# Two heads' sums of a perceiver block: transposes and VectorE additions in place of products with a folding matrix

**Profile.** The page is one execution under the profiler, slowest core; times in us unless marked ns, Lnnn a source line. Parts: engine busy times, 40 slices in busy tenths (PEclk is TensorE's granted clock), DMA queues, the critical chain, the costliest instruction groups (busy, mean ns, idle before and its releaser), DMA issues.

```text
span 1491.7 us, 43052 instructions
## 1 busy us (share of the span) xinstructions
PE 1466.5 (98%) x19476; PEld 990.4 (66%) x19476; DVE 1338.5 (90%) x1068; ACT 1142.4 (77%) x1360; POOL 38.9 (3%) x50
## 2 busy tenths in 40 slices
PE   8999899999999999999999999999999999999998
PEld 5575466666666666666666666666666678877787
DVE  3867999999999999999999999999999986685666
ACT  3456799999999999999999999999999954144211
POOL 1010400000000000000000000000000000000000
PEclk8999899999999999999999999999999999999999
DMA  9848230000000000003000000000000030230001
GB/s 352 301 142 240 59 81 2 2 2 2 2 2 2 2 2 2 2 2 108 2 2 2 2 2 2 2 2 2 2 2 2 2 106 1 60 111 0 0 1 57
DMA packets 39052, 62.53 MB, mean 42 GB/s; under 512 B 3346, under 2 KB 14674, under 8 KB 38482
## 3 DMA queue, kind: packets, MB, share of 16 engines
q1 hardware_dynamic: 38868, 59.76, 12.4%
HBM read 51.27 MB, written 2.10 MB: 36 GB/s over the span
## 4 chain that ended last, share of the span: by engine, by line
PE 87%; DVE 9%; ACT 2%; issue 1%; DMA 1%; PEldq 0%; SPq 0%; DVEq 0%; PEld 0%; ACTq 0%
PE psum L1672 29%; PE psum L1721 28%; PE psum L1466 11%; PE psum L1690 7%; PE psum L1507 4%; DVE arena L1175 3%; PE psum L1495 3%; DVE late_parts L928 1%; PE psum L1887 1%; PE psum L1889 1%; PE psum L1888 1%; ACT arena L698 1%; DVE bn L894 1%; DMA arena<-in_ctx_dram 1%; ACT arena L553 0%
## 5 line engine op out<-in xcount | busy, mean ns | idle before, releaser
L1175 DVE TENSOR_TENSOR arena<-arena 128x2048 bf16<-128x2048 f32 (+1 forms) x456 | 1010.8, 2287 | 9.1 <-ACT arena L698 8.8
L698 ACT ACTIVATE arena<-psum 128x1024 f32<-128x1024 f32 x1024 | 960.8, 1033 | 58.8 <-PE psum L1672 58.6
L1721 PEld LDWEIGHTS psum<-arena 128*128 128x128 bf16 x14560 | 566.2, 98 | 217.6 <-DVE arena L1175 5.2
L1672 PE MATMUL psum<-arena 98*128 98x512 f16 x2048 | 614.2, 381 | 4.5 <-ACT arena L698 3.0
L1721 PE MATMUL psum<-arena 128*128 128x65 f16 x14560 | 593.6, 193 | 0.3 <-DVE arena L1175 0.3
L1466 PE MATMUL psum<-late_parts 128*128 128x512 f32 x864 | 204.4, 392 | 2.4 <-DVE late_parts L928 2.4
L1672 PEld LDWEIGHTS psum<-arena 98*128 98x128 f16 x2048 | 130.8, 98 | 108.0 <-ACT arena L698 101.4
L1466 PEld LDWEIGHTS psum<-late_parts 128*128 128x128 f32 x864 | 160.6, 188 | 37.3 <-DVE late_parts L928 2.1
L1690 PE MATMUL psum<-arena,resid 128*33 128x512 f32 x448 | 118.8, 609 | 0.0
L944 DVE COPY arena<-psum 128x1024 f32<-128x1024 f32 x32 | 39.1, 1222 | 49.1 <-PE psum L1495 49.0
L864 ACT ACTIVATE arena<-psum 128x512 f32<-128x512 f32 x16 | 9.6, 598 | 89.5 <-PE psum L1466 89.4
(11 more groups left out here) (190 smaller groups left out, 667.5 us busy)
## 6 DMA issues: line engine op xcount, KB each, us to landing
arena<-in_ctx_dram SPq DMA_DIRECT2D x32, 1024.0 KB, 7.9
arena<-in_L_attn_w_qkv_dram SPq DMA_DIRECT2D x3, 1024.0 KB, 9.6
resid<-in_x_dram SPq DMA_DIRECT2D x4, 512.0 KB, 8.7
arena<-arena SPq DMA_DIRECT2D x8, 256.0 KB, 3.9
arena<-in_L_ffn_Wu_dram SPq DMA_DIRECT2D x8, 256.0 KB, 5.2
arena<-in_L_ffn_Wv_dram SPq DMA_DIRECT2D x8, 256.0 KB, 5.3
arena<-in_L_ffn_Wo_dram SPq DMA_DIRECT2D x2, 1024.0 KB, 8.9
out_dram<-resid SPq DMA_DIRECT2D x8, 256.0 KB, 2.2
```

The source lines that it names most:

```text
L698: nc.scalar.activation(place_of(g), psum[:, sl:sl + 2, :].rearrange("p a n -> p (a n)"), ACT.Exp, scale=SCALE).then_inc(s["exp_done"], 1)
L1175: nc.vector.tensor_tensor(prob_lo[:, first - 1:first - 1 + size].rearrange("p a n -> p (a n)"), both, hi, ALU.subtract).then_inc(s["lo_rea ...
L1672: last = nc.tensor.matmul(psum[:, 2 * (g % 2) + a, :], kparts[0:3 * DH + 2, first:first + P], qparts[0:3 * DH + 2, b * H + h, :], start=Tr ...
L1721: mm = nc.tensor.matmul(psum[:, 4 + n % 2, t * OC:(t + 1) * OC], lhs, v, start=first and a == 0 and t == 0 and part == 0, stop=False, skip ...
```

**Old kernel.**

| | before |
|---|---|
| time, median of 3 | 1491.64 us |
| the profiled execution's own time / its span | 1493.75 / 1491.70 us |
| TensorE matmul busy | 1466.5 us (98%) |
| VectorE busy | 1338.5 us (90%) |
| ScalarE busy | 1142.4 us (77%) |
| VectorE's splitting in the cross attention (L1175) | 456 operations, 1010.8 us |
| ScalarE's exponentials (L698) | 1024 operations, 960.8 us |
| products with the folding matrix (L1701) | 32 records in 4 groups, at 468, 694, 982 and 1200 us |
| ScalarE's idle time ahead of copy_whole (L730) / of copy_sums of head 14 (L716) | 2.1 us in 2 / 2.7 us in 2 |

**Reference program.**

```python
x = x + xattn(layernorm(x), ctx, ctx, w_q, w_kv, w_concat)     # x (2, 512, 512), ctx (2, 8192, 512)
x = x + linear_attn(layernorm(x), w_qkv, b_qkv, w_proj, b_proj)
x = x + ffn(layernorm(x), gate_w, Wu, Wv, Wo)                  # 8 experts, 2 per token

def xattn(q, kv, ...):                                         # kv and mem are the same context
    qh = (q @ w_q).reshape(B, L, 16, 32).transpose(0, 2, 1, 3)
    kvp = c @ w_kv
    k, v = kvp[..., :32], kvp[..., 32:]
    prob = softmax(einsum('bhid,bjd->bhij', qh, k) / sqrt(32))
    out = einsum('bhij,bjd->bhid', prob, v)
    return out.transpose(0, 2, 1, 3).reshape(B, L, D) @ w_concat
```

**Change tried.** The copied bank (now 98 rows of it) is turned back by four float32r transposes, which write the same PSUM bank (turn_whole). VectorE adds from there: for head 15 it copies the first half's 33 columns into `sums`, clears the columns of the low part and adds the second half; for head 14 it adds both halves to the split sums. These additions stand behind the third round after the head's last whole step, those of head 14 of the second batch behind the last steps. ScalarE copies head 14's split sums as those of any other head, and copy_whole is gone, as are the folding matrix and its three GpSimd operations.

```diff
     RESID_TILES = 124
+
+    WHOLE_ROWS = 3 * DH + 2
     ONE, LOW = DH, DH + 1
...
             ring_words = parts_of_arena("ring_words", {64: 32}, same)[64][:].rearrange("p (g t d) -> p g t d", g=4, t=4)
+        with ExitStack() as same:
+            whole_words = parts_of_arena("whole_words", {154: 2}, same)[154]
         late_parts = parts_of_arena("late_parts", {0: 8, 8: 8, 16: 8, 24: 8, 32: 8, 40: 8, 48: 8, 56: 16, 72: 8, 80: 8, 88: 8,
...
         WC_FROM, WC_EVERY = 12, 8
+
+        ADD_WHOLE = (STEPS + 2, 3)
         HEADS_FROM, HEADS_EVERY = 6, 5
...
                 step(nc.gpsimd.memset(lower[:, e, 0:e], 1.0))
-            step(nc.gpsimd.memset(fold[:], 0.0))
-            step(nc.gpsimd.tensor_copy(fold[0:DH + 1, 0:DH + 1], ident[0:DH + 1, 0:DH + 1]))
-            step(nc.gpsimd.tensor_copy(fold[2 * DH:3 * DH + 1, 0:DH + 1], ident[2 * DH:3 * DH + 1, 2 * DH:3 * DH + 1]))
             assert done[0] == CONSTS
...
                     act.wait_ge(s["wc_moved"], 16)
-                if h == MIXED:
-                    act.wait_ge(s["whole_folded"], 2 * b + 2)
-                else:
-                    act.wait_ge(s["prob_slot_free"], last_split[b, h] + 1 + NP)
+                act.wait_ge(s["prob_slot_free"], last_split[b, h] + 1 + NP)
                 nc.scalar.copy(sums[:, b * H + h].rearrange("p t c -> p (t c)"),
...
                     act.wait_ge(s["late_key_lo"], LATE_PARTS)
-                nc.scalar.copy(whole_out[0:3 * DH + 1], psum[0:3 * DH + 1, 6 + h % 2, :]).then_inc(s["whole_read"], 1)
-
-            def copy_whole(b):
-
-                act.wait_ge(s["whole_folded"], 2 * b + 1)
-                nc.scalar.copy(sums[:, b * H + WHOLE_HEAD].rearrange("p t c -> p (t c)"),
-                               psum[:, 6 + WHOLE_HEAD % 2, 0:LT * OC]).then_inc(s["whole_slot_free"], 1)
+                if (b, h) != (0, WHOLE_HEAD):
+                    act.wait_ge(s["whole_turned"], 2 * b + (h == MIXED))
+                nc.scalar.copy(whole_out[0:WHOLE_ROWS], psum[0:WHOLE_ROWS, 6 + h % 2, :]).then_inc(s["whole_read"], 1)
 
...
                 for b in range(B):
-                    for h in range(MIXED):
+                    for h in range(SPLIT):
                         if g == last_split[b, h] + NP:
...
                         read_whole(b, WHOLE_HEAD)
-                    if g == last_whole[b, WHOLE_HEAD] + 2 * NP:
-                        copy_whole(b)
                     if g == min(last_whole[b, MIXED] + NP, ALL_STEPS - 1):
                         read_whole(b, MIXED)
-                    if g == last_whole[b, MIXED] + 2 * NP:
-                        copy_sums(b, MIXED)
 
...
 
+            def add_whole(b, h):
+
+                dve.wait_ge(s["whole_turned"], 2 * b + 1 + (h == MIXED))
+                dve.wait_ge(s["out_slot_free"], 2 + b * SPLIT + (SPLIT if h == MIXED else 1))
+                both = psum[:, 6 + h % 2, :].rearrange("p (t c) -> p t c", t=LT)
+                to = sums[:, b * H + h, :, 0:DH + 1]
+                if h == MIXED:
+                    link(nc.vector.tensor_tensor(to, both[:, :, 0:DH + 1], to, ALU.add))
+                else:
+                    nc.vector.memset(sums[:, b * H + h, :, LOW:OC], 0.0)
+                    link(nc.vector.tensor_copy(to, both[:, :, 0:DH + 1]))
+                nc.vector.tensor_tensor(to, both[:, :, 2 * DH:3 * DH + 1], to, ALU.add).then_inc(s["whole_added"], 1)
+
             def reciprocals(b):
...
                 dve.wait_ge(s["out_slot_free"], 2 + (b + 1) * SPLIT)
-                dve.wait_ge(s["whole_slot_free"], b + 1)
+                dve.wait_ge(s["whole_added"], 2 * b + 2)
                 return nc.vector.reciprocal(sum_rec[:, us], sums[:, us, :, ONE])
...
 
+                if r == ADD_WHOLE[0]:
+                    add_whole(b, WHOLE_HEAD)
+                if b and r == ADD_WHOLE[1]:
+                    add_whole(0, MIXED)
                 if b == 0:
...
             split_heads(1)
+            add_whole(1, MIXED)
             link(reciprocals(1))
...
                     if b:
-                        pe.wait_ge(s["whole_slot_free"], b)
-                        pe.wait_ge(s["whole_read"], 2 * b)
+                        pe.wait_ge(s["whole_added"], 1 + (h == MIXED))
 
...
 
-            def fold_whole(b, h):
+            def turn_whole(b, h):
 
                 pe.wait_ge(s["whole_read"], 2 * b + 1 + (h == MIXED))
-                bank = 4 + (b * SPLIT + MIXED) % 2 if h == MIXED else 6 + h % 2
                 for t in range(LT):
-
-                    mm = nc.tensor.matmul(psum[:, bank, t * OC:(t + 1) * OC], whole_out[0:3 * DH + 1, t * P:(t + 1) * P],
-                                          fold[0:3 * DH + 1], start=h != MIXED, stop=True, skip_group_check=True)
-                mm.then_inc(s["whole_folded"], 1)
+                    last = nc.tensor.transpose(psum[:, 6 + h % 2, t * P:t * P + WHOLE_ROWS].bitcast(F32R),
+                                               whole_words[0:WHOLE_ROWS, t * P:(t + 1) * P], ident_r[0:WHOLE_ROWS, 0:WHOLE_ROWS])
+                last.then_inc(s["whole_turned"], 1)
 
...
                         if g == min(last_whole[b, h] + NP + NP // 2, ALL_STEPS - 1):
-                            fold_whole(b, h)
+                            turn_whole(b, h)
                 if g == ALL_STEPS - 5:
```

More of the change, by code:

```diff
@@ L43, in perceiver_block @@
     SCALE = float(DH) ** -0.5
-    CONSTS = 2 + 1 + 3 + 9 + E + 3
+    CONSTS = 2 + 1 + 9 + E + 3
     OC = 2 * DH + 1
@@ L100, in perceiver_block @@
         v_rest = sb("v_rest", [P, B * KT - RESID_TILES, DH + 1])
-        fold = sb("fold", [P, OC])
         with ExitStack() as same:
@@ L265, in perceiver_block @@
             max_scores max_read shift_cols shift_tp shift_ready shift_loaded shift_final xT_tp xT_copied
-            scores_ready exp_done lo_ready prob_slot_free out_slot_free whole_read whole_folded whole_slot_free heads_ready sums_done wc_moved x_back0 x_back1
+            scores_ready exp_done lo_ready prob_slot_free out_slot_free whole_read whole_turned whole_added heads_ready sums_done wc_moved x_back0 x_back1
             wqkv_loaded0 wqkv_loaded1 wqkv_loaded2 wproj_loaded wc_high wc_split concat_tp concat_copied concat_split concat_mm concat_added ffnw_loaded bias_loaded
```

**Effect.** New time over old: 0.998, so close to no change.

| | before | after |
|---|---|---|
| time, median of 22 | 1491.76 us (1490.35 to 1493.66) | 1488.47 us (1488.00 to 1491.51) |
| the profiled execution's own time / its span | 1493.75 / 1491.70 us | 1488.05 / 1486.20 us |
| second to last whole step of the attention (112 rounds) | 1007.79 us | 1004.96 us |
| length of the three rounds that hold the fold / the turning | 10.47, 10.47, 10.47 us | 9.26, 9.41, 9.25 us |
| VectorE's idle time ahead of its splitting (between 200 and 1199 us) | 8.8 us | 4.4 us |

The kernel is faster by 3.3 us: the ratio is 0.998, with a 95% interval of 0.9973 to 0.9986. The spans of the two profiled executions differ by 5.5 us, more than the medians do, since 2.71 us of that lie ahead of the second whole step: it starts at 185.73 us before and at 183.02 us after.

The account below looks back on a forecast made before the run. TensorE and ScalarE were taken to keep each other going, with VectorE nearly full. Three folds' 2.8 us, plus 0.4 at the end, minus 0.4 on VectorE, gave 2.8 us saved: 1488.8 us, between 1487.3 and 1490.5 us.

Parts of the forecast that it names:

- Nearly full: Cross attention: VectorE has little room while TensorE and ScalarE keep each other going; a plain round takes 8.91 us.
- The saving per fold: Rounds with a fold in the attention: a fold costs about 0.45 us instead of 1.4, saving 0.95 us at three places.
- The ordinary copy: Round with the fold: ScalarE's copy of another head's sums makes up 0.15 us of the extra 1.56 us.
- The price on VectorE: Attention stage: eight small added operations take 0.1 to 0.2 us off at each of three places, 0.4 us in the sum.
- The end of the stage: End of the attention: the fourth fold stands ahead of the next products on TensorE, 0.4 us more saved.
- The rival: Attention: VectorE sets the pace, ten new operations cost about 2.8 us, savings are lost, 1494.4 us; chance of slower 0.06.

**Why the prediction was right.**

**The result and its cause.** The kernel took 1488.47 us instead of 1491.76 us, against a forecast of 1488.8 us. The main cause is what happens three times in the attention stage where the sums of an unsplit head (head 15 in either batch, head 14 in the first) are brought into the layout of the others, by the fold before and by the transposes now: a round of nine steps, in which TensorE did the slower products and then waited for ScalarE's exponentials, and which took 10.47 us, takes 9.26, 9.41 and 9.25 us, 3.49 us less in all. Two halves make that up. ScalarE no longer stands waiting for TensorE with the next exponentials behind that wait: 0.63 us of TensorE's time per event. And TensorE does four transposes in 0.34 us instead of folding products in 0.93 us: 0.59 us. Each half was shown by itself. With ScalarE's copies moved four steps later and nothing else changed in the kernel before, the rounds fell to 9.83 us. With the transposes done twice in the changed kernel, they grew to 9.61, 9.76 and 9.61 us.

**What bounds the stage.** The prediction said that TensorE and ScalarE keep each other going, with VectorE nearly full. This holds: 0.34 us more of transposes on TensorE came out as 0.35 us more per round, and ScalarE's wait, moved away alone, gave 0.64 us per round. "Nearly full" was nearer to the edge than it sounds: with 0.66 us more on VectorE in each batch, the rounds behind it grew by 0.66 us.

**The saving per fold.** It was forecast as 0.95 us for each of the three rounds and measured as 1.21, 1.06 and 1.22 us. The prediction had split the 1.56 us by which such a round exceeded a plain one into 0.94 us of products, 0.47 us of waiting and 0.15 us of an ordinary copy, ScalarE's copy of another head's sums. The 0.47 us are the idle time that the trace shows on TensorE, whose matmul ends are modelled; from the starts of the scores, 1.55 us apart where 0.92 us is plain, the wait is 0.63 us, and the run with the later copies confirms it with 0.64 us. The ordinary copy costs nothing in that round: it runs beside the fold, and beside the transposes. For head 14 the copy of the split sums moves to another place in the round; the step behind it takes 1.06 us where 0.92 us is plain, 0.14 us more, and that round is 9.41 us. That the copy is the cause is read from this step and was not tested. The four transposes took 0.34 us and not 0.42 us, which was the weight loads' time of another group with 128 rows and columns.

The Trainium skill, on the page "TensorE: Matmul & The Clock Gate", section "Part 4: PE-mode transpose", says that a transpose, measured for 128x128 in bf16, takes some 275 ns in a kernel's context and leaves its result in PSUM, so that a VectorE copy has to follow. The trace comes near it, with 248 ns a record of 98x98 in float32r, but the records overlap: a group of four holds TensorE for 0.34 us, and a group of eight for 0.68 us. What has to follow in PSUM is here the addition itself. The Trainium skill, on the page "FP8 and Floating Point Precision", section "TensorE Precision Notes", says that true FP32 takes four passes through the array. That fits the side on which the difference lies: a folding product, in float32, held TensorE for 0.23 us (0.93 / 4) and a transpose, in float32r, for 0.085 us (0.34 / 4); no run here varied the type alone.

**The price on VectorE.** It was forecast as 0.1 to 0.2 us at each of three places, 0.4 us together; it was 0.44 us, 0 and 0.23 us, 0.67 us together. The size of the additions was about right, 0.17 + 0.23 + 0.29 us that hold up the splitting by 0.56 us. The price was drawn from TensorE's weight loads, which already waited for VectorE, about 0.3 us at most places, behind thirteen operations that were put down at 0.69 us each (twelve take 0.68 to 0.69 us, one 0.54 us). But such a wait is not yet a price: the two longest, of 0.39 us, stand in rounds of 8.97 and 8.98 us, 0.07 us longer than plain ones. Wrong was also the spread: where VectorE has a reserve nothing comes through, where it has none nearly all does. With VectorE's copy of head 15's first half done three times instead of once, all of the 0.66 us that this takes came through, in either batch.

How large the reserve is can be read from the trace before: by how much the last split of the round ends ahead of the value products that read it. At the first additions of head 15 that is 0.19 us, since one split of this round, beside GpSimd's cast of weights, takes 2.70 us where the median is 2.28 us, as in all four rounds with such a cast; at those of head 14 it is 0.75 us, and at the second ones of head 15 0.61 us. Where TensorE waits for VectorE the distance is 0.06 us, and it is nowhere less, so 0.13, 0.69 and 0.55 us could be used up. By this estimate 0.43 us of the first 0.56 us come through (0.44 us measured), and nothing of the 0.53 us of head 14 (0 measured). In the second batch the additions leave 0.09 us of the distance and the round is not longer; but from start to start four splits take 8.81 us when nothing holds them, against a plain round of 8.91 us, so that VectorE gains back only 0.10 us a round, and two rounds later an operation of 0.69 us that stood there before finds too little: there the 0.23 us come through. This was worked out afterwards; no run moved the additions to a place with more reserve.

**The end of the stage.** It was forecast as 0.4 us. The first concat product starts 1.33 us behind the last value products where it took 1.88 us, a gain of 0.55 us that is still there at the end: the last matmul of the profiled executions ends 6.19 us earlier, the last whole step starts 5.54 us earlier. The remaining 0.10 us are within what the five profiles differ by behind the first concat product (286.80 to 287.08 us to the end of the last matmul). The two additions at this place did fit into ScalarE's old wait, as was forecast.

**The sum.** 3.49 - 0.67 us in the stage is 2.82 us, which the distance from the second to the last whole step shows as 2.83 us; with 0.55 us at the end it is 3.4 us, and the medians differ by 3.3 us. The forecast sum of 2.8 us erred low on the saving by 0.6 us and on the end by 0.15 us, and low on VectorE's price by 0.3 us, which offset each other in part: that the total came so near is partly luck.

**The other side.** The rival was that VectorE sets the pace, so that its ten new operations cost 2.8 us and the savings are lost, 1494.4 us. Its first half is true behind the additions. What it missed is that VectorE, too, stood idle at each fold, for up to 1.9 us, because ScalarE brought no exponentials, and that its four splits, which it took to need the whole 8.91 us of a round, take 8.81 us when nothing holds them. Ahead of its splitting it was idle for 8.8 us between 200 and 1199 us before and for 4.4 us after, while the new operations hold it for 0.56 us behind the first additions of head 15 and 0.53 us behind those of head 14.

**What to carry to other kernels.**

Here ScalarE's wait for one result held back the exponentials behind it, and with them TensorE and VectorE: before an operation is replaced, see whether its reader can simply come later, since moving ScalarE's copies by four steps alone gave 1.9 us, where the whole change gave 3.4 us. Where two engines are within 0.1 us of each other per round of 8.9 us, an operation added to the second is not free. What it will cost can be estimated beforehand: take how far ahead of their readers that engine's results are ready at this place, and what it has gained back since its last extra operation. And compare kernels of this kind by the distance between recurring operations in the trace: it told 0.05 us apart where the executions of one kernel differed by 3 us.

**What the runs showed that was not expected.**

Four float32r transposes of 98 rows took 0.34 us of TensorE in a group, with 248 ns a record. A copy of 128x132 elements from PSUM to SBUF on VectorE with the wait for its own end costs 0.33 us when such copies follow each other, 0.23 us being its record alone. The second whole step started at 183.0 to 185.8 us in the five profiles, and the order of these starts does not follow the change. It goes with the granted TensorE clock over the first 40 us in part: the two latest starts, 185.7 us (the kernel before) and 185.8 us (the changed kernel with two more copies), have 0.87, the three others, at 183.0 to 183.7 us, have 0.91, 1.00 and 1.00. What sets the clock there was not tried.
